# Retention block: projections reordered, gate projections spread over the norm, squares summed in pairs

### What is the reference?

```python
def _L0_attn_ref(x, ...):                      # x is 512 tokens by 512 features
    q = x @ Wq.T;  v = x @ Wv.T
    state_t = lam * state_{t-1} + v_t          # a scan over the tokens
    y = q * state
    mu = mean(y);  var = mean(square(y - mu))  # over the features of a token
    y = (y - mu) * rsqrt(var + LN_EPS) * ln_g + ln_b
    y = y * silu(x @ Wg.T)
    return y @ Wo.T

def lpbq_dequant(w):                           # used for w_down of _L0_ffn_ref
    wb = w.reshape(O, I // 32, 32)
    s = max(max(abs(wb), -1) / 7, 1e-12)
    return (clip(round(wb / s), -8, 7) * s).reshape(O, I)
```

### Which lines change?

All four value and query projections come first, in pairs; the four gate projections follow: one before the last mean product, two after it, and one after the products that sum the squares. GpSimd adds the squares of tiles 0 and 1, and of 2 and 3, so that eight products of one column remain of sixteen. One fill of six goes, and the other has five instead of six matmuls. ScalarE makes gate 0 after its loop over the weight pieces, gates 1 and 2 after the squares and gate 3 after the root. Of the four w_down pieces, the whole of the last and the second half of pieces 1 to 3 move into the feed-forward block; the second half of piece 0 moves behind the subtraction of the mean.

```diff
-            scale_pieces(pool)
+            for p in range(PIECES - 1):
+                scale_piece(pool, p)
             pool.wait_ge(s1_abs, 8)
             pool.partition_all_reduce(COLS[:, 56:64], COLS[:, 48:56], P, RADD).then_inc(pool_marks, 1)
+            for h in range(2):
+                pool.wait_ge(s1_sq, 2 * h + 2)
+                pool.tensor_tensor(SQ[:, 2 * h, :], SQ[:, 2 * h, :], SQ[:, 2 * h + 1, :], ALU.add).then_inc(pool_marks, 1)
         def s1_act(act, link):
...
                     act.wait_ge(raw_in[r % 2], 16 * (r // 2 + 1))
                     act.activation(WABS[:, r % 2, :], WABS[:, r % 2, :], ACT.Abs,
                                    accum_out=COLS[:, 48 + r:49 + r]).then_inc(s1_abs, 1)
-                add_round(act, e)
+                if e < PIECES - 1:
+                    add_round(act, e)
                 if e < DT - 1:
                     for r in (2 * e + 2, 2 * e + 3):
                         act.wait_ge(s1_abs, r - 1)
                         act.dma_start(WABS[:, r % 2, :], a["w12"][r]).then_inc(raw_in[r % 2], 16)
-                act.wait_ge(s1_proj, 3 * e + 3)
-                act.activation(GATE[:, e, :], PS[:, (3 * e + 2) % 8, :], ACT.Silu, scale=1.0 / W_UP).then_inc(s1_gate, 1)
+            def gate(e):
+                act.wait_ge(s1_proj, 2 * DT + e + 1)
+                act.activation(GATE[:, e, :], PS[:, e, :], ACT.Silu, scale=1.0 / W_UP).then_inc(s1_gate, 1)
+            gate(0)
             for e in range(DT):
                 act.wait_ge(s1_cent, e + 1)
                 act.activation(SQ[:, e, :], Y[:, e, :], ACT.Square).then_inc(s1_sq, 1)
+            gate(1)
+            gate(2)
             act.wait_ge(pe_marks, PE_MARK["s1_var"])
             act.activation(TOKEN_RSTD, PS[:, 5, 0:NT], ACT.Sqrt, bias=EPSC[:, 0:1]).then_inc(act_marks, 1)
+            gate(3)
             norm_act(act, 2)
         def s1_dve(dve, link):
             split_x_dve(dve, 1)
-            requantise(dve, link, 0)
+            block_scales(dve, link, 0)
             for e in range(DT):
-                dve.wait_ge(s1_proj, 3 * e + 1)
-                dve.tensor_tensor_scan(STATE[:, e, :], LAM[:, e:e + 1].to_broadcast([P, N]), PS[:, (3 * e) % 8, :],
+                dve.wait_ge(s1_proj, 2 * e + 1)
+                dve.tensor_tensor_scan(STATE[:, e, :], LAM[:, e:e + 1].to_broadcast([P, N]), PS[:, 2 * e, :],
                                        0.0, ALU.mult, ALU.add).then_inc(s1_state, 1)
                 dve.wait_ge(s1_state, e + 1)
-                dve.wait_ge(s1_proj, 3 * e + 2)
-                dve.scalar_tensor_tensor(out=Y[:, e, :], in0=PS[:, (3 * e + 1) % 8, :], scalar=1.0 / (W_UP * W_UP),
+                dve.wait_ge(s1_proj, 2 * e + 2)
+                dve.scalar_tensor_tensor(out=Y[:, e, :], in0=PS[:, 2 * e + 1, :], scalar=1.0 / (W_UP * W_UP),
                                          in1=STATE[:, e, :], op0=ALU.mult, op1=ALU.mult).then_inc(s1_y, 1)
-                if e < DT - 1:
-                    requantise(dve, link, 1 + e)
+                if e < 2:
+                    block_scales(dve, link, 1 + e)
             dve.wait_ge(s1_y, DT)
             dve.wait_ge(pe_marks, PE_MARK["s1_mean"])
             for e in range(DT):
                 dve.tensor_tensor(Y[:, e, :], Y[:, e, :], PS[:, 4, :], ALU.subtract).then_inc(s1_cent, 1)
+            turn_piece(dve, link, 0)
             dve.wait_ge(act_marks, ACT_MARK["s1_std"])
             dve.reciprocal(TOKEN_RSTD, TOKEN_RSTD).then_inc(dve_marks, 1)
             dve.wait_ge(pe_marks, PE_MARK["s1_spread"])
...
         def s1_pe(pe):
             pe.wait_ge(s1_w_lo, 5)
+            def project(at, n, e):
+                for c in range(DT):
+                    if at == 0:
+                        pe.wait_ge(xt_ready, DT + c + 1)
+                    cols = slice(e * P, (e + 1) * P)
+                    ins = matmul_split(pe, PS[:, at % 8, :], (RW_HI[:, n, c, cols], RW_LO[:, n, c, cols]),
+                                       (XT_HI[:, c, :], XT_LO[:, c, :]), c, DT)
+                ins.then_inc(s1_proj, 1)
+            def mean(d):
+                return pe.matmul(PS[:, 4, :], MEANW[:, :], Y[:, d, :], start=(d == 0), stop=(d == DT - 1))
             for e in range(DT):
-                for n in range(3):
-                    g = 3 * e + n
-                    if g >= 8:
-                        pe.wait_ge((s1_state, s1_y, s1_gate)[(g - 8) % 3], (g - 8) // 3 + 1)
-                    for c in range(DT):
-                        if g == 0:
-                            pe.wait_ge(xt_ready, DT + c + 1)
-                        cols = slice(e * P, (e + 1) * P)
-                        ins = matmul_split(pe, PS[:, g % 8, :], (RW_HI[:, n, c, cols], RW_LO[:, n, c, cols]),
-                                           (XT_HI[:, c, :], XT_LO[:, c, :]), c, DT)
-                    ins.then_inc(s1_proj, 1)
-                    if g in (8, 10):
-                        for d in {8: (0, 1), 10: (2,)}[g]:
-                            pe.wait_ge(s1_y, max(d + 1, 2))
-                            pe.matmul(PS[:, 4, :], MEANW[:, :], Y[:, d, :], start=(d == 0), stop=False)
+                project(2 * e, 0, e)
+                project(2 * e + 1, 1, e)
+            pe.wait_ge(s1_y, DT - 1)
+            for d in range(DT - 1):
+                mean(d)
+            pe.wait_ge(s1_state, 1)
+            project(2 * DT, 2, 0)
             pe.wait_ge(s1_y, DT)
-            pe.matmul(PS[:, 4, :], MEANW[:, :], Y[:, DT - 1, :], start=False, stop=True).then_inc(pe_marks, 1)
-            fill(pe, 7, 6)
-            pe.wait_ge(s1_gate, 2)
-            for e in range(DT):
-                pe.wait_ge(s1_sq, e + 1)
+            mean(DT - 1).then_inc(pe_marks, 1)
+            project(2 * DT + 1, 2, 1)
+            project(2 * DT + 2, 2, 2)
+            for h in range(2):
+                pe.wait_ge(pool_marks, POOL_MARK[("s1_sq01", "s1_sq23")[h]])
                 for t in range(NT):
-                    ins = pe.matmul(PS[:, 5, t:t + 1], SQ[:, e, t * P:(t + 1) * P], MEANW[:, 0:1],
-                                    start=(e == 0 and t == 0), stop=(e == DT - 1 and t == NT - 1))
+                    ins = pe.matmul(PS[:, 5, t:t + 1], SQ[:, 2 * h, t * P:(t + 1) * P], MEANW[:, 0:1],
+                                    start=(h == 0 and t == 0), stop=(h == 1 and t == NT - 1))
             ins.then_inc(pe_marks, 1)
+            project(2 * DT + 3, 2, 3)
             pe.wait_ge(dve_marks, DVE_MARK["s1_rstd"])
             for t in range(NT):
                 ins = pe.matmul(PS[:, 6, t * P:(t + 1) * P], TOKEN_RSTD[:, t:t + 1].to_broadcast([P, P]), IDENT[:, :],
                                 start=True, stop=True)
             ins.then_inc(pe_marks, 1)
-            fill(pe, 2, 6)
+            pe.wait_ge(s1_gate, 1)
+            fill(pe, 0, 5)
             for e, rows in ((0, (0, 1)), (1, (0, 1)), (2, (0,)), (3, (0,)), (2, (1,)), (3, (1, 2, 3))):
                 pe.wait_ge(s1_mod, e + 1)
                 for t in rows:
...
         def hidden_int(g):
             return HALVES[:, g // PER, 1, (g % PER) * N:(g % PER + 1) * N]
+        def block_scales(dve, link, p):
+            dve.wait_ge(s2_raw[p], 16 * (PAIRS + 1 if p < 2 else 1))
+            w = FRAW[:, p, :].rearrange("p (k s) -> p k s", s=QB)
+            link(dve.tensor_reduce(BSC[:, p, :], w, AX.X, ALU.max, apply_absolute_value=True))
+            link(dve.tensor_scalar(BSC[:, p, :], BSC[:, p, :], 1.0 / 7.0, 1e-12, ALU.mult, ALU.max))
+            dve.reciprocal(BRC[:, p, :], BSC[:, p, :]).then_inc(s2_brc, 1)
+        def turn_piece(dve, link, p):
+            w = FRAW[:, p, :].rearrange("p (k s) -> p k s", s=QB)
+            dve.wait_ge(s2_rounded, GU_PIECES + p + 1)
+            link(dve.scalar_tensor_tensor(out=w, in0=w, scalar=ROUND,
+                                          in1=BSC[:, p, :].unsqueeze(2).to_broadcast([P, NBLK, QB]),
+                                          op0=ALU.subtract, op1=ALU.mult))
+            dve.transpose(FWP[:, p, :], FRAW[:, p, :]).then_inc(s2_w, 1)
+        def scale_piece(pool, p):
+            w = FRAW[:, p, :].rearrange("p (k s) -> p k s", s=QB)
+            pool.wait_ge(s2_brc, GU_PIECES + p + 1)
+            pool.tensor_tensor(w, w, BRC[:, p, :].unsqueeze(2).to_broadcast([P, NBLK, QB]),
+                               ALU.mult).then_inc(s2_scaled, 1)
         def add_round(act, p):
             act.wait_ge(s2_scaled, GU_PIECES + p + 1)
...
             for n in range(5):
                 pool.wait_ge(s2_mag, n + 1)
                 pool.partition_all_reduce(AR[:, n:n + 1], AM[:, n:n + 1], P, RMAX).then_inc(s2_all, 1)
+                if n == 0:
+                    scale_piece(pool, PIECES - 1)
         def s2_act(act, link):
+            def dn_hi(p):
+                act.wait_ge(s2_w, WEIGHTS)
+                act.activation(DN_HI[:, p].rearrange("p a b -> p (a b)"), FWP[:, p, :], ACT.Copy,
+                               scale=W_UP).then_inc(s2_w_hi, 1)
```

(17 more changed lines are left out.)

### What does the profiler show before the change?

The page is one execution under the profiler, slowest core; times in us unless marked ns, Lnnn a source line. Parts: engine busy times, 40 slices in busy tenths (PEclk is TensorE's granted clock), DMA queues, the critical chain, the costliest instruction groups (busy, mean ns, idle before and its releaser), DMA issues.

```text
span 1058.9 us, 14579 instructions
## 1 busy us (share of the span) xinstructions
PE 1009.5 (95%) x4892; PEld 476.9 (45%) x4892; DVE 815.4 (77%) x1207; ACT 488.0 (46%) x721; POOL 404.0 (38%) x221
## 2 busy tenths in 40 slices
PE   7999999999999999999959999999999899988997
PEld 3444444444444444544424444444452254565453
DVE  3576666799999847576997599999876869477896
ACT  2355555576666766514682210011046624446363
POOL 5377787500000083100001376776417634282003
PEclk9999999999999999899979999999999999999998
DMA  6156455443354066502020364454300110000001
GB/s 227 64 187 203 153 194 168 161 163 119 122 195 141 19 238 238 199 0 100 1 80 1 117 230 180 157 227 144 90 7 2 51 33 1 1 2 1 2 1 40
DMA packets 41947, 112.70 MB, mean 106 GB/s; under 512 B 4624, under 2 KB 15408, under 8 KB 35760
## 3 DMA queue, kind: packets, MB, share of 16 engines
q1 hardware_dynamic: 38704, 101.13, 27.4%
q10 hardware_dynamic: 2880, 9.96, 2.9%
q0 software_dynamic: 320, 1.05, 0.4%
HBM read 103.18 MB, written 7.34 MB: 104 GB/s over the span
## 4 chain that ended last, share of the span: by engine, by line
PE 82%; DVE 12%; ACT 3%; issue 2%; POOL 1%; POOLq 0%; DVEq 0%; ACTq 0%
PE PS L280 6%; PE PS L281 6%; PE PS L282 6%; PE PS L907 5%; PE PS L908 5%; PE PS L1970 5%; PE PS L1969 5%; PE PS L909 5%; PE PS L1968 5%; PE PS L876 5%; PE PS L878 5%; PE PS L877 5%; PE PS L274 3%; DVE arena L1892 2%; PE PS L848 2%
## 5 line engine op out<-in xcount | busy, mean ns | idle before, releaser
L907 PE MATMUL PS<-arena 128*128 128x512 f16 x256 | 97.0, 379 | 0.3 <-DVE arena L795 0.2
L876 PE MATMUL PS<-arena 128*128 128x512 f16 x256 | 97.0, 379 | 0.0
L877 PE MATMUL PS<-arena 128*128 128x512 f16 x256 | 97.0, 379 | 0.0
L878 PE MATMUL PS<-arena 128*128 128x512 f16 x256 | 97.0, 379 | 0.0
L1968 PE MATMUL PS<-arena 128*128 128x512 f16 x256 | 97.0, 379 | 0.0
L1969 PE MATMUL PS<-arena 128*128 128x512 f16 x256 | 97.0, 379 | 0.0
L1970 PE MATMUL PS<-arena 128*128 128x512 f16 x256 | 97.0, 379 | 0.0
L909 PE MATMUL PS<-arena 128*128 128x512 f16 x256 | 97.0, 379 | 0.0
L908 PE MATMUL PS<-arena 128*128 128x512 f16 x256 | 97.0, 379 | 0.0
L280 PE MATMUL PS<-XT,arena 128*128 128x512 f16 x216 | 81.8, 379 | 3.4 <-DVE XT L315 3.1
L710 DVE TENSOR_TENSOR arena<-PS,arena 128x512 f32<-128x512 f32 x64 | 43.6, 681 | 52.4 <-ACT arena L587 51.6
(11 more groups left out here) (404 smaller groups left out, 2360.9 us busy)
## 6 DMA issues: line engine op xcount, KB each, us to landing
arena<-in_ctxT SPq DMA_DIRECT2D x32, 1024.0 KB, 6.0
arena<-in_ctx SPq DMA_DIRECT2D x16, 1024.0 KB, 5.3
arena<-in_w ACTq DMA_DIRECT2D x8, 1024.0 KB, 6.0
arena<-in_w SPq DMA_DIRECT2D x8, 1024.0 KB, 6.7
XN<-in_ffnGU SPq DMA_DIRECT2D x16, 384.0 KB, 3.4
XN<-in_WinT SPq DMA_DIRECT2D x16, 290.0 KB, 5.1
gu_hi<-arena SPq DMA_DIRECT2D x16, 192.0 KB, 3.4
gu_lo<-arena SPq DMA_DIRECT2D x16, 192.0 KB, 3.6
```

The lines of the kernel that those rows point to most:

```text
L876: pe.matmul(bank, CHI[:, b, e, cols], QHI[:, e, :], start=(e == 0), stop=False)
L877: pe.matmul(bank, CHI[:, b, e, cols], QLO[:, e, :], start=False, stop=False)
L878: ins = pe.matmul(bank, CLO[:, b, e, cols], QHI[:, e, :], start=False, stop=(e == DT - 1))
L907: pe.matmul(PS[:, t, :], PHI[:, j, cols], CHI[:, b, j, :], start=False, stop=False)
```

### How fast was the old version?

| | us |
|---|---|
| three runs | 1059.43, 1060.42, 1061.9 |
| the profiled execution, timed | 1060.63 |
| its span in the profile | 1058.9 |
| TensorE busy | 1009.5 (95%) |
| VectorE busy | 815.4 (77%) |
| ScalarE busy | 488.0 (46%) |
| GpSimd busy | 404.0 (38%) |

### What was expected?

TensorE was taken to bound the block, with ScalarE's order using up its 4.3 us gain; the output product starting near 447.2 us without a slow start wins 0.1 + 0.4 = about 0.5 us: 1059.9 us, range 1057.4 to 1062.3.

### What happened to the run time?

Change in run time: +0.6%.

| | before | after |
|---|---|---|
| median, us | 1060.42 (5 runs, 1056.99 to 1061.9) | 1066.4 (5 runs, 1064.8 to 1066.78) |
| profiled execution, timed | 1060.63 | 1066.78 |
| its span | 1058.9 | 1065.0 |
| mean granted clock | 0.987 | 0.982 |

The changed kernel is slower: ratio 1.006, interval 1.004 to 1.0079. That lies outside the predicted range.

A forecast was written before the change was run, and what follows sets the result against it.

The forecast's parts named there:

- The bound, and ScalarE in order: TensorE bounds the block, but ScalarE's last magnitude piece delays gate 0 and the squares to 438.0 us; TensorE idles about 4 us.
- the second GpSimd sum ends near 439.1: GpSimd's second add of squares, priced at 0.95 us, ends near 439.1 us, and the square sums near 440.1.
- The clock: The low stretch moves from about 441.3-448.1 to 437.3-444.1 us: gate 3 loses 2 us, the spread takes 1.0 instead of 2.08.
- The deferred w_down work: Moved into the next block, it adds 6 us to VectorE there and is expected to stay behind TensorE.
- If TensorE alone counted: TensorE's work up to the spread would end near 440.5 instead of 444.8 us, a gain of 4.3 us, not expected.
- The other side: Slower case: deferred work or a longer low clock delays TensorE by 2 us, to 1062.4 us; chance of slower 0.17.

### Why was the prediction wrong?

The prediction was 1059.9 us with a range of 1057.4 to 1062.3; a change within 0.2% was given 0.53 and a slower kernel 0.17. Measured were 1066.4 us after 1060.42. The direction and the range were both missed.

**The bound, and ScalarE in order: right but for a table load.** It was said that TensorE would be through with values, queries, mean products and gates 0 to 2 near 433.7 us and then wait, because ScalarE must take its last magnitude piece (load landing near 433) before gate 0 and the squares. TensorE became idle at 434.5, the piece started at 433.24, and the squares ended at 439.2 instead of 438.0 us. The difference is mostly a table load of 1.28 us ahead of gate 0, which was overlooked: before it had stood at 410.23 us, off the path. The Trainium skill, page "ScalarE: Activation LUTs", section "What ACT_TABLE_LOAD costs", gives about 1283 ns for one and about 1380 ns of drain beside it. This trace has the same 1.28 us and no drain: the load starts 0.02 us behind the operation before it, and gate 0 starts 0.02 us behind the load.

**The failed step: "the second GpSimd sum ends near 439.1".** It ended near 445.5 us (443.07 + 2.47). The sum was priced as a third of a longer add, 0.95 us, and the way from the all-reduce to the adds was put at nothing, without a reason. Each add took 1.25 us, a small miss. The large one is that the partition all-reduce of the weight magnitudes stands right ahead of the adds, and GpSimd did not begin the first add until 7.26 us after it, 4.8 us after its two squares were there. The profile shows this only as idle time ended by "issue", behind an entry MODIFY_POOL_CONFIG of GpSimd's sequencer; what the engine does in it stays open. That gap is the main cause of the slowdown. With the all-reduce moved behind the adds, and nothing else changed, the first projection matmul to the first output product took 47.5 instead of 52.3 us (45.5 before the change), and the kernel 1063.26 instead of 1066.4 us. With the adds put on GpSimd as the only change to the kernel before, it took 1071.37 instead of 1060.63 us, with a gap of 11.0 us. With the adds taken out of the changed kernel, and TensorE summing all sixteen products again, it took 1064.27 us and the stretch 48.7.

The gap could have been read beforehand: the trace before has 9.07 us of GpSimd idle, ended by "issue", behind the last all-reduce of the next block. It harmed nothing there, and so it looked like nothing.

**The clock: right in kind, too small in size.** It was said that an earlier idle stretch would bring the 1.2 GHz stretch forward at its old length, so that gate 3 loses 2 us but the spread gains one. The granted clock did fall earlier, at 437.1 us after TensorE had gone idle at 434.5. But the idle time was 9.9 us instead of about 4, and the low stretch lasted to 450.8 us, 13.7 instead of 6.8 us. With the all-reduce behind the adds the idle time was 4.8 us and the low stretch 6.8 us again. Gate 3 lost 1.5 us, the spread ran at full clock in 1.05, and the last products that sum the squares ran at half speed. With 44 unread matmuls in the idle stretch and the gap left as it was (6.89 us), the part from the first projection matmul to the first output product took 48.6 instead of 52.3 us; of the 3.7 us saved about 2.8 are the clock's, the rest comes from an earlier weight load and a shorter gap. The whole time did not follow: 1066.46 us, and why is not shown. With 22 unread matmuls and the all-reduce behind the adds the same part took 43.9 us, and the kernel 0.9987 of the time before (0.9977 to 0.9996).

**The deferred w_down work: right.** It was expected to stay behind TensorE in the next block, and does: from the first feed-forward matmul to the next all-reduce there are 503.47 - 470.49 = 32.98 us before and 510.75 - 477.73 = 33.02 us after, while VectorE is busy for 29.6 instead of 23.4 us of it, close to the 6 us expected.

**"If TensorE alone counted": in part reachable.** The 4.3 us that TensorE's work alone would save were rightly not forecast, but for a reason that was only half of it. With the all-reduce behind the adds and the unread matmuls 1.6 of them were there (43.9 against 45.5 us), and 2.3 with the squares ahead of gate 0 as well (43.2 us). Of the 1.6 up to 0.9 is luck: the last weight piece landed that much earlier in this trace than in the changed kernel's. That there is a gain is confirmed by the whole times, its size is not; the 2.3 stand in one trace only, since the ratio of 0.9981 spans 0.9962 to 1.0001.

**The other side.** The strongest way to a slower kernel was said to be the deferred work or a longer low clock, 1062.4 us. The longer low clock came, but behind TensorE's longer wait for GpSimd, which was not among the ways considered.

### What carries over to other kernels?

Before work is given to GpSimd, look at what GpSimd does just before it: an ordinary operation behind a partition all-reduce began 6.9 to 11 us after it here, and an all-reduce behind an ordinary operation about 6 us after it, with nothing in the profile but "issue". Put operations of a kind together, and the switch where nobody waits. Of the 7.26 us in the changed kernel 2.4 passed before the first two squares were ready and cost nothing. A price for an add taken from among other ordinary operations says nothing of the first one behind an all-reduce. Where work is moved out of a queue, ask also what its first use of a function table had been hiding behind, and if TensorE gets a wait, count the clock behind it as well.

### What did the runs show of the hardware?

- GpSimd's idle time between a partition all-reduce and an ordinary operation behind it was 7.26 and 6.89 us where no load was running, 8.86 to 9.49 us in eight traces at a DMA share of 0.58 to 0.64, and 11.0 us at 0.86. That loads lengthen it is a guess: no run changed the load alone.
- In the other direction, from an ordinary operation to the all-reduce, it was 5.70, 5.79, 5.86 and 6.09 us. The Trainium skill, page "GPSIMD Engine Reference", section "Instruction dispatch", gives about 6 us for the first call to freshly loaded code; the traces agree in this direction.
- An fp32 product of one column depends much on the clock: sixteen took 6.99 us where all ran at 1.2 GHz, 4.03 where most ran at 2.4, and eight took 3.57 us at 1.2 GHz and 1.87 at 2.4.
- Low stretches of the clock come and go in parts of the program that no edit touched: a mean of 0.85 from 765 to 785 us with the 44 unread matmuls, 1.00 in the changed kernel. What decides it stays open.
